# Loads of weights, beta, experts and output weights cut into pieces and placed over each head's time

**Profile.** How to read it: one execution, slowest core, us unless ns; L and a number is a source line. 1 busy time by engine, 2 the same in 40 slices (tenths; PEclk the granted TensorE clock), 3 DMA queues, 4 the chain that set the end, 5 groups by cost and what they waited for, 6 DMA issues and landing times. The chain is left out here.

```text
span 533.6 us, 22871 instructions; the slowest of 8 cores (516.7 to 533.6 us)
## 1 busy us (share of the span) xinstructions
PE 476.2 (89%) x9388; PEld 333.0 (62%) x9388; DVE 356.2 (67%) x995; ACT 346.7 (65%) x834; POOL 69.2 (13%) x138
## 2 busy tenths in 40 slices
PE   3566899989999998989998999999979988999897
PEld 2223566656666666666666666666656666676686
DVE  2645568868888886865886889787768886233200
ACT  2185567949797877774977797777767883345100
POOL 2020202020303030302030303020203020000000
PEclk9879569979999998986998899798999998789999
DMA  5213030303031211110312031111150000000000
GB/s 115 65 25 92 4 95 8 101 4 100 6 101 27 77 45 60 44 59 6 103 32 79 9 101 45 36 44 33 45 182 8 4 8 4 10 1 5 20 10 11
DMA packets 25706, 24.34 MB, mean 46 GB/s; under 512 B 14979, under 2 KB 20451, under 8 KB 25603
## 3 DMA queue, kind: packets, MB, share of 16 engines
q1 hardware_dynamic: 25603, 22.87, 15.6%
HBM read 21.49 MB, written 0.29 MB: 41 GB/s over the span
## 5 line engine op out<-in xcount | busy, mean ns | idle before, releaser
L1187 DVE TENSOR_TENSOR KB<-KB,tree 128x256 f32<-128x256 f32 (+1 forms) x112 | 48.9, 437 | 18.1 <-PE pair_p L595 10.9
L445 POOL TENSOR_TENSOR f_fix<-f_series,f_pos 128x512 f32<-128x512 f32 x16 | 20.3, 1269 | 305.9 <-DVE f_series L1125 305.9
L1198 DVE TENSOR_TENSOR KQ<-KQ,tree 128x384 f32<-128x384 f32 x96 | 52.0, 542 | 0.0
L455 POOL TENSOR_TENSOR tree<-tree 128x384 f32<-128x384 f32 (+2 forms) x96 | 43.0, 448 | 50.9 <-ACT tree L885 44.7
L966 ACT ACTIVATE X<-solve_p 128x64 f32<-128x64 f32 (+1 forms) x96 | 24.4, 255 | 30.9 <-PE solve_p L648 28.3
L546 PE MATMUL fv_p<-xnT,weights 128*128 128x512 f32 x64 | 41.6, 739 | 1.4 <-DVE f_series L1125 1.4
L648 PE MATMUL solve_p<-T,pairT 32*32 32x16 f32 x2048 | 32.3, 187 | 8.8 <-issue 8.3
L936 ACT ACTIVATE pairT<-pair_p 128x64 f32<-128x64 f32 x64 | 14.6, 228 | 37.3 <-PE pair_p L595 36.6
L1111 DVE SCALAR_TENSOR_TENSOR acc_k<-proj,par,acc_k 128x511 f32<-128x511 f32 (+2 forms) x48 | 35.9, 749 | 3.7 <-ACT acc_k L836 1.0
L595 PE MATMUL pair_p<-KQ,KB 128*32 128x16 f32 (+1 forms) x2048 | 33.4, 200 | 4.5 <-issue 3.8
L648 PEld LDWEIGHTS solve_p<-T,pairT 32*32 32x32 f32 x2048 | 25.1, 114 | 18.9 <-issue 13.2
(11 more groups left out here) (199 smaller groups left out, 1129.5 us busy)
## 6 DMA issues: line engine op xcount, KB each, us to landing
weights<-in_wh SPq DMA_DIRECT2D x16, 512.0 KB, 3.6
betaT<-beta_scratch SPq DMA_DIRECT2D x16, 256.0 KB, 4.0
wo_s<-in_wo SPq DMA_DIRECT2D x4, 512.0 KB, 6.9
gate_w<-in_gate_t SPq DMA_DIRECT2D x4, 440.0 KB, 4.7
up_w<-in_up_t SPq DMA_DIRECT2D x4, 440.0 KB, 5.4
down_w<-in_down_t SPq DMA_DIRECT2D x3, 512.0 KB, 5.1
AqT<-Aq_blocks SPq DMA_DIRECT2D x64, 8.0 KB, 3.2
V_tok<-in_x SPq DMA_DIRECT2D x1, 512.0 KB, 4.2
```

Of the source, the lines that this page charges most:

```text
L455: pool.tensor_tensor(decays(n, l + 1).unsqueeze(2), of[:, :, 0:1], of[:, :, 1:2], ALU.mult).then_inc(s.tree_step, 1)
L1187: dve.tensor_tensor(early, early, of[:, 0:last // (2 * L), 1:2].broadcast_to([P, last // (2 * L), L]), ALU.mult).then_inc(s.decay_step, 1)
L1198: dve.tensor_tensor(late, late, of[:, :, 0:1].broadcast_to([P, (KQT * P - first) // (2 * L), L]), ALU.mult).then_inc(s.decay_step, 1)
```

**Old kernel.**

| what | value |
|---|---|
| timed, three runs | 543.18, 542.94, 540.17 us, median 542.94 |
| span of the slowest core (core 4) in the profiled execution | 533.6 us |
| spans of the eight cores | 516.7 to 533.6 us |
| mean granted TensorE clock: core 4, and core 5 (the shortest span) | 0.906, 0.934 |
| busy: TensorE, VectorE, ScalarE | 476.2 us (89%), 356.2 us (67%), 346.7 us (65%) |
| TensorE idle with nothing released ("issue"), all lines of its waits | 24.4 us in 27 gaps |
| instruction fetch on the DMA engines | 103 packets, 1.47 MB |
| time from one U copy to the next, 169.12 us to 380.66 us | 24.6, 27.2, 30.3, 24.1, 27.8, 24.0, 26.7, 26.7 us |

**Reference program.**

```python
def _L0_attn_ref(hidden_states, Wq, Wk, Wv, ...):     # B=4, S=512, HID=256, H=16 heads, D=128
    q = _l2norm(x @ Wq); k = _l2norm(x @ Wk); v = x @ Wv
    q, k, v = (causal_conv4_silu(z) for z in (q, k, v))
    beta = sigmoid(x @ Wb)
    g = -exp(A_log) * softplus((x @ Wfa) @ Wfb + dt_bias)
    # over the tokens t, per head, state S of 128 x 128:
    #   S = S * exp(g_t);  err = v_t - k_t S;  S = S + beta_t k_t err;  out_t = q_t S
    gate = (x @ Wga) @ Wgb
    out = rmsnorm(attn) * rms_scale * sigmoid(gate)
    return out @ Wo

def reference(...):
    xn = _layernorm(x)
    s = _L0_attn_ref(xn, ...)
    g = _silu(_L0_ffn_ref(xn, ...))    # 8 experts of 176, the best 2 per token, and a shared one of 352
    return x + s * g
```

**Modification.** The weights of a head go in five pieces (q, k and v at 128 KB, f and gate at 64 KB), beta in two halves, the expert weights in 46 pieces of about 110 to 128 KB, four to a head, and the output weights in sixteen pieces of 128 KB over heads 12 to 15. Each weight piece waits only for the projection that used its part of the buffer. The beta, expert and output-weight pieces wait besides for a given count of `err_filled`, which TensorE raises four times in a slot. The order strings are split into an opening, a steady part and an ending, each walked entry by entry; on TensorE, ScalarE, VectorE and GpSimd they spell out the sequence that the slots gave before, and on SyncE the sequence is a new one. The opening and ending strings of the other four engines are left out here.

```diff
-EXPERT_LOADS = 4 * HK + -(-(FM - 1) // 4) + 1
-WO_LOADS = 4
+WIDTHS = 4
+EXPERT_LOADS = 2 * WIDTHS * 2 * HK + FM
+WO_LOADS = H
+PARTS = 5
+BETA_PARTS = 2
 EARLY_CHUNKS = TURN * TURNS_LEFT
...
+SP_OPENING = """
+    load.1:2 load.3:2 load.0:2 load.2:2 load.4:2 expert.0:2 beta.0:2 beta.1:2 load.1:3 load.3:3 expert.1:2
+    load.0:3 expert.2:2 load.2:3 expert.3:2 spread_u:0 load.4:3 load.1:4 beta.0:3 expert.0:3 spread_q:0 load.3:4
+    beta.1:3 load.0:4 expert.1:3 load.2:4 expert.2:3 spread_u:1 load.4:4 expert.3:3 load.1:5 load.3:5"""
 SP_ORDER = """
-    spread_q@0 spread_u@1 load@4"""
+    beta.0@3 spread_q@0 load.0@4 expert.0@3 beta.1@3 expert.1@3 load.2@4 expert.2@3 spread_u@1 load.4@4 expert.3@3
+    load.1@5 load.3@5"""
+SP_ENDING = """
+    beta.0:15 spread_q:12 wo:0 wo:1 beta.1:15 wo:2 spread_u:13 wo:3 spread_q:13 wo:4 wo:5 wo:6 spread_u:14 wo:7
+    spread_q:14 wo:8 sel:0 wo:9 wo:10 spread_u:15 wo:11 spread_q:15 wo:12 wo:13 wo:14 wo:15"""
 
...
+def walk(order, steps):
+
+    for entry in order.split():
+        step, n = entry.split(":")
+        name, *which = step.split(".")
+        steps[name](int(n), *map(int, which))
...
-    FIRST = -max(int(entry.split("@")[1]) for entry in (PE_ORDER + ACT_ORDER + DVE_ORDER + POOL_ORDER + SP_ORDER).split())
-    OPENING, HEADS = range(FIRST, FIRST + 2), range(FIRST + 2, H + TURNS_LEFT)
+    SLOTS = range(1, 12)
...
+            def load_part(n, i):
+
+                if n >= H:
+                    return
+                done, columns = ((s.q_proj, slice(0, HK * D)), (s.k_proj, slice(HK * D, 2 * HK * D)),
+                                 (s.v_proj, slice(2 * HK * D, 3 * HK * D)), (s.f_proj, slice(3 * HK * D, (3 * HK + 1) * D)),
+                                 (s.gate_proj, slice((3 * HK + 1) * D, WCOLS)))[i]
+                at_least(sp, done, n - 1)
+                sp.dma_start(weights[:, n % 2, columns], wh[n][:, columns]).then_inc(weights_loaded[n % 2], 16)
+
             def load_weights(n):
-
-                at_least(sp, s.q_proj, n - 1)
-                at_least(sp, s.gate_proj, n - 1)
-                at_least(sp, s.k_proj, n - 1)
-                at_least(sp, s.v_proj, n - 1)
-                at_least(sp, s.f_proj, n - 1)
-                sp.dma_start(weights[:, n % 2, :], wh[n]).then_inc(weights_loaded[n % 2], 16)
-
-            def load_beta(n):
+                for i in (1, 3, 0, 2, 4):
+                    load_part(n, i)
+
+            def load_beta(n, i):
 
                 at_least(sp, s.decay_step, DECAYS * (n - 2) + 1 if n >= 2 else 0)
-                sp.dma_start(betaT[:, n % 2, :], beta_scratch[n].partition_broadcast(P)
+                if n >= 3:
+                    sp.wait_ge(s.err_filled, NT * (n - 3) + i)
+                rows = slice(i * P // BETA_PARTS, (i + 1) * P // BETA_PARTS)
+                sp.dma_start(betaT[rows, n % 2, :], beta_scratch[n].partition_broadcast(P // BETA_PARTS)
                              ).then_inc(beta_loaded[n % 2], 16)
 
...
-            load_beta(0)
-            load_beta(1)
+            for n in range(2):
+                for i in range(BETA_PARTS):
+                    load_beta(n, i)
             def by_rows(w):
                 return w.rearrange("(k p) n -> p k n", p=P)
 
-            half = FALL // 2
-            late_loads = [(k.gate_w[:, i, c:c + half], by_rows(gate_t)[:, i, c:c + half])
-                          for i in range(HK) for c in (0, half)]
-            late_loads += [(k.up_w[:, i, c:c + half], by_rows(up_t)[:, i, c:c + half])
-                           for i in range(HK) for c in (0, half)]
-            whole = down_t[0:(FM - 1) * P, :].rearrange("(m p) n -> p m n", p=P)
-            late_loads += [(k.down_w[:, m:min(m + 4, FM - 1), :], whole[:, m:min(m + 4, FM - 1), :])
-                           for m in range(0, FM - 1, 4)]
-            late_loads.append((k.down_w[0:REST, FM - 1, :], down_t[(FM - 1) * P:FALL, :]))
+            width = FALL // (2 * WIDTHS)
+            late_loads = [(k.gate_w[:, i, c:c + width], by_rows(gate_t)[:, i, c:c + width])
+                          for i in range(HK) for c in range(0, FALL, width)]
+            late_loads += [(k.up_w[:, i, c:c + width], by_rows(up_t)[:, i, c:c + width])
+                           for i in range(HK) for c in range(0, FALL, width)]
+            late_loads += [(k.down_w[0:min(P, FALL - m * P), m, :], down_t[m * P:min((m + 1) * P, FALL), :])
+                           for m in range(FM)]
             assert len(late_loads) == EXPERT_LOADS
             wo_by_head = wo.rearrange("(h p) n -> p h n", p=P)
 
-            def load(n):
-                if n >= 2:
-                    load_weights(n)
-                    load_beta(n)
-                if 2 <= n < 2 + EXPERT_LOADS:
-                    sp.dma_start(*late_loads[n - 2]).then_inc(k.weights_loaded, 16)
-                if n == H - 1:
-                    for h in range(0, H, H // WO_LOADS):
-                        sp.dma_start(k.wo_s[:, h:h + H // WO_LOADS, :], wo_by_head[:, h:h + H // WO_LOADS, :]
-                                     ).then_inc(k.wo_loaded, 16)
+            def load_expert(n, i):
+                at = WIDTHS * (n - 2) + i
+                if at < EXPERT_LOADS:
+
+                    if n >= 3:
+                        sp.wait_ge(s.err_filled, NT * (n - 3) + i + 1)
+                    sp.dma_start(*late_loads[at]).then_inc(k.weights_loaded, 16)
+
+            def load_wo(h):
+
+                sp.wait_ge(s.err_filled, NT * (H - WO_LOADS // NT) + h + 1)
+                sp.dma_start(k.wo_s[:, h, :], wo_by_head[:, h, :]).then_inc(k.wo_loaded, 16)
 
...
-            run(SP_ORDER, (*OPENING, *HEADS), dict(load=load, spread_q=spread_queries, spread_u=spread_inverse))
-
-            sp.wait_ge(s.q_proj, H)
-            sp.wait_ge(s.gate_proj, H)
-            sp.wait_ge(s.k_proj, H)
-            sp.wait_ge(s.v_proj, H)
-            sp.wait_ge(s.f_proj, H)
-            sp.dma_start(sel[:, 0:FROUT * P], expert_sel_d).then_inc(s.sel_loaded, 16)
+            def load_sel(n):
+                sp.wait_ge(s.q_proj, H)
+                sp.wait_ge(s.gate_proj, H)
+                sp.wait_ge(s.k_proj, H)
+                sp.wait_ge(s.v_proj, H)
+                sp.wait_ge(s.f_proj, H)
+                sp.dma_start(sel[:, 0:FROUT * P], expert_sel_d).then_inc(s.sel_loaded, 16)
+
+            steps = dict(load=load_part, sel=load_sel, beta=load_beta, expert=load_expert, wo=load_wo, spread_q=spread_queries, spread_u=spread_inverse)
+            walk(SP_OPENING, steps)
+            run(SP_ORDER, SLOTS, steps)
+            walk(SP_ENDING, steps)
 
...
-                pe.wait_ge(weights_loaded[n % 2], 16 * (n // 2 + 1))
+                pe.wait_ge(weights_loaded[n % 2], 16 * PARTS * (n // 2 + 1))
...
-            run(PE_ORDER, OPENING, steps)
-            route_logits()
-            route_turn()
-            run(PE_ORDER, HEADS, steps)
+                         chunk_gate=chunk_gate_proj, chunk_up=chunk_up_proj, chunk_weight=chunk_weights, logits=route_logits, route_turn=route_turn)
+            walk(PE_OPENING, steps)
+            run(PE_ORDER, SLOTS, steps)
...
-                dve.wait_ge(beta_loaded[n % 2], 16 * (n // 2 + 1))
+                dve.wait_ge(beta_loaded[n % 2], 16 * BETA_PARTS * (n // 2 + 1))
...
```

More of the change, by code:

```diff
@@ L48 @@
 TREE = [sum(KQT * P >> i for i in range(l)) for l in range(LEVELS + 1)]
-PE_ORDER = """
[L53 to L58, removed]
+PE_OPENING = """
+    k_proj.0:0 k_proj.1:0 f_proj:0 logits:0 route_turn:0 q_proj:0 q_sum:0 k_sum:0 v_proj.0:0 v_proj.1:0
+    gate_proj:0 k_proj.0:1 k_proj.1:1 turn_v:0 query_pairs:0 f_proj:1 pairs.0:0 q_proj:1 pairs.1:0 x.1:0
+    pairs.2:0 update.1:0 q_sum:1 x.2:0 pairs.3:0 update.2:0 k_sum:1 pairs.4:0 x.3:0 v_proj.0:1 update.3:0
+    v_proj.1:1 x.4:0 pairs.5:0 update.4:0 x.5:0 pairs.6:0 update.5:0 gate_proj:1 x.6:0 k_proj.0:2 update.6:0
+    turn_kb:0 k_proj.1:2 turn_v:1 err.0:0 query_pairs:1 f_proj:2 state.0:0 pairs.0:1 q_proj:2 rest.1:0 pairs.1:1
+    err.1:0 x.1:1 state.1:0 pairs.2:1 update.1:1 q_sum:2 rest.2:0 x.2:1 pairs.3:1 err.2:0 update.2:1 k_sum:2
+    state.2:0 pairs.4:1 x.3:1 v_proj.0:2 update.3:1 v_proj.1:2 rest.3:0 x.4:1 pairs.5:1 err.3:0 update.4:1
+    out.2:0 out.3:0 x.5:1 pairs.6:1 update.5:1 gate_proj:2 out_sum:0 x.6:1 k_proj.0:3 update.6:1 turn_kb:1
+    k_proj.1:3 turn_v:2 err.0:1 query_pairs:2 f_proj:3"""
@@ new lines @@
+PE_ORDER = """
+    state.0@0 pairs.0@1 q_proj@2 rest.1@0 pairs.1@1 err.1@0 x.1@1 state.1@0 pairs.2@1 update.1@1 q_sum@2
+    rest.2@0 x.2@1 pairs.3@1 err.2@0 update.2@1 k_sum@2 state.2@0 pairs.4@1 x.3@1 v_proj.0@2 update.3@1
+    v_proj.1@2 rest.3@0 x.4@1 pairs.5@1 err.3@0 update.4@1 out.2@0 out.3@0 x.5@1 pairs.6@1 update.5@1
+    gate_proj@2 out_sum@0 x.6@1 k_proj.0@3 update.6@1 turn_kb@1 k_proj.1@3 turn_v@2 err.0@1 query_pairs@2
+    f_proj@3"""
+PE_ENDING = """
+    state.0:12 pairs.0:13 q_proj:14 rest.1:12 pairs.1:13 err.1:12 x.1:13 state.1:12 pairs.2:13 update.1:13
```

(128 more changed lines are left out.)

33 lines of the change are left out of this document (14 added, 19 removed).

**After the run.** The kernel now needs 3.5% less time.

The changed kernel takes 521.83 us (median of four runs, 520.7 to 526.9), the kernel before in the same comparison 543.06 us. The ratio is 0.965, 95% interval 0.959 to 0.972: faster by 3.5%. The profiled execution took 522.81 us and its spans are 502.3 to 521.0 us.

A forecast was written before the change was run, and what follows sets the result against it. TensorE, busy 89% of the span, was taken to bound the heads; 2.3 us a head over 13 loaded heads gave at most 30 us, of which 16 us off 543 made about 527 us, range 510 to 548.

The forecast's parts named there:

- both joints: In the heads: the load lump delays TensorE's own instruction fetch, and the resulting stop then costs clock.
- The term that was mis-sized: Loaded heads: 2.3 us a head over 13 heads, at most 30 us; a little over half taken, 16 us.
- The rival that was named: In nearly every head, loads beside small matmuls bring stops near 1 us: about 555 us; slower by over 1%, chance 0.12.
- a lump of about 1.2 MB: In each loaded slot: loads issued together, about 1.2 MB, said to delay TensorE's instruction fetch; the change removes it.
- the 0.40 us read there: In the fast 24.1 us slot: longest TensorE stop shown with nothing released, 0.40 us, clock staying at 1.00.
- not nine: On SyncE: the change adds about nine more transfers a slot, for which SyncE has time.
- a stop of that length costs clock: In the slow 30.3 us slot: behind TensorE's 1.25 us stop the granted clock fell to 0.50.

**Why the prediction was right.**

**Its range and direction held.** It gave 527 us, 510 to 548, most likely faster; 521.83 us came out.

**The cause: bunched loads held up TensorE's instruction fetch, and the long stops cost clock.** The prediction read this from two neighbouring slots of 30.3 and 24.1 us (a slot is one step of the pipeline over the heads). The experiments bear it out at both joints. With the loads taken out of the heads (weights and beta of heads 2 to 15 left out, the rest loaded ahead) the kernel took 513.35 us against 541.68 us, stops of 0.95 us or more between 100 and 400 us fell from 7.1 to 1.1 per core, and the clock there rose from 0.94 to 0.99. With a stop of 1.30 us put into each head of that same kernel, the clock fell to 0.91, 69 of 120 slots took 26.8 us or more, and the ratio to the kernel before went from 0.946 to 1.008. With a stop of 0.5 us the clock stayed at 0.99 and the ratio was 0.954. What the change did lies between: 4.5 such stops per core, clock 0.98, slots over 26 us down from 51 to 16 of 120, 21 us off the time.

**The fetch itself, counted in the traces.** Every stop with nothing released stands at the same place of a block of 256 of TensorE's records (185 of 185 before the change, 190 of 190 after), and ends 1.2 to 1.6 us after a 16 KB packet of TensorE's instruction queue. So the stops are waits for the next block. How the loads delay that packet is seen where the beta and expert loads of before run, in the blocks that TensorE begins 6 to 9 us after a copy of U (100 to 400 us, eight cores):

| kernel | blocks | median time from the block's begin to its fetch packet | followed by a stop |
|---|---|---|---|
| before | 45 | 2.80 us | 38 |
| whole transfers at three places of the slot | 46 | 2.05 us | 17 |
| the change | 42 | 1.48 us | 5 |
| no loads in the heads | 51 | 1.48 us | 7 |

The stops of these rows add to 41.4 us on the eight cores before and to 4.1 us in the change. In the blocks begun 9 to 15 us after the copy of U, stops are frequent with and without loads: 93 of 124 blocks before, 121 of 138 in the change, 115 of 144 with no loads, 94.8, 90.5 and 67.6 us together. There the change took nearly nothing away. No run moved the fetch alone, and why the packet waits behind the loads, in a queue that is not theirs, stays open.

**How the gain divides.** The mean span of the cores fell by 17.7 us (526.8 to 509.1). TensorE's busy time fell by 15.0 us for the same instructions (471.0 to 456.0), which is the clock; its stops with nothing released fell by 4.3 us (23.9 to 19.6); its other waits rose by 1.6 us. The slots say the same: 35 fewer slow ones on eight cores, 4.4 a core, each some 3.5 us longer than the others, its stops included.

**The term that was mis-sized.** The prediction took 2.3 us a head over 13 heads as the most to be had, 30 us, and a little over half of it, 16 us. The ceiling was good: without loads in the heads 28 us were gained. The share was too low, 21 us of the 28, as the longest stop fell from 4.79 to 2.49 us and the low clock follows the long stops above all. Of the slots of before, 27 of the 28 whose longest stop was 1.5 us or more had over 1 us at half clock, 15 of the 26 with 0.95 to 1.5 us, and 18 of the 66 others. The change left 5 slots of the first kind.

**The rival that was named** had loads beside the small matmuls make a stop near 1 us in nearly every head, for 555 us. It was half right: the stops did not become fewer (18.1 per core before, 19.4 after, between 100 and 400 us). But few were long: 4.5 of 0.95 us or more per core in some twelve heads, against 7.1 before. It did happen on the slowest core, which has slots of 28.7 and 28.8 us in a row, the first with stops of 1.03 and 2.18 us.

**Which part of the change does it.** The prediction did not part size from place. The same pieces issued all together at the old place gave 531.05 us against 541.68 us (2.0%); whole transfers at three places of the slot gave 528.25 us (2.3%); pieces and places together 3.5%. Each alone does a little over half by its median. For size alone the interval (0.976 to 0.984) lies apart from the change's (0.959 to 0.972), so it is not enough; for place alone (0.963 to 0.991) they overlap, and that it falls short is likely and not shown. The wait of their own on TensorE's progress does nothing that shows: without it the kernel took 520.33 us against 541.68 us, ratio 0.959 beside 0.965 with it, probably since the weight pieces and the copy of U in SyncE's sequence have waits that set the same pace.

**The lump was smaller than it was taken for.** The prediction spoke of a lump of about 1.2 MB. In the slow slot the 512 KB of weights were issued at 223.30 us and had landed when beta and the experts, about 0.7 MB, followed at 227.84 and 228.21, and the stop came after these. So 0.7 MB were enough. Three smaller readings were off too, none in the sum of 527 us. The fast slot held a stop longer than the 0.40 us read there, and kept its clock all the same (core 4, kernel before):

```profile
269.64 0.36 PE L648 MATMUL solve_p<-T,pairT 32*32 32x16 f32 x19 [0.54 <-issue]
```

SyncE got eight more transfers a slot (eleven for three), not nine; and the 555 us of the rival, 1.1 us more in each of the 13 heads of the sum, would be 557.

**A rule read too firmly.** The prediction said that a stop of that length costs clock, from one pair of slots. It costs it sometimes: two stops of 1.30 us in neighbouring slots of one core were followed by clock 1.00 and by clock 0.50. My later estimate of 560 to 580 us for a stop in every head failed at this, at 542.3 us. The Trainium skill, page "TensorE: Matmul & The Clock Gate", Part 1 on the HAM clock gate, says that the clock passes either half or all pulses, by how busy TensorE has been recently, and that the number of matmuls at the low clock when a kernel starts varies from run to run. The rows agree on the two levels, with 1.00 and 0.50 and values between them only where a stretch holds both. No run here looks at how the start varies.

**What to carry to other kernels.**

When an engine that runs long sequences of tiny instructions shows idle time with nothing released, look at what the data queues do just then, and whether the clock falls behind it. Count the engine's records, too: stops that come at multiples of one number of records are waits for the next block of instructions. Loads that nothing waits for can still cost time: here 28 us of 542, of which cutting them to about 128 KB and placing them over the head's time brought back 21. A direct way to know what is to be had is to run once with the loads left out, and once with a stop of known length put in. And look up which load is on the way when the stop comes: here it was the second burst, of 0.7 MB, and not the weights.

**What the runs showed of the hardware.**

- TensorE's instructions come in blocks of 256, one 16 KB packet each: all its stops with nothing released, in every kernel here, stand at one place of such a block, and end 1.0 to 1.7 us after the packet's end.
- That packet begins late behind a burst of loads: 2.80 us (median) after TensorE entered the block where 0.7 MB were on the way, 1.48 us at the same place of the slot without loads.
- The same stop of TensorE can cost nothing more or some 2 us more: with 1.30 us in each head the slots were 24.0 to 25.4 us or 26.8 to 28.1 us, with none between.
- A stop put in by hand gives the instruction fetch time: 1.30 us per head cut the stops marked issue from 9.3 to 2.0 us per core between 100 and 400 us, so that its own cost is probably paid back in part.
- With no loads at all the fetch still makes stops, 16.5 per core between 100 and 400 us, 9.3 us together and 1.34 us at most.
- Half as many DMA packets again (25,706 to 38,971) for the same bytes raised the queue's share of the DMA engines from 15.6% to 17.8%, and no run here shows a cost of it.
